# Scores in head pairs over two PSUM banks, upward FFN products in the transposes' banks, and new instruction lists for five engines' layer loop

## The chip, the cores and the metric

The program runs on all eight cores of one Trainium2 chip. Each core takes one of eight sequences and computes all of it; nothing is exchanged between cores. The metric is the device time of the slowest core, in microseconds (us). A core has five engines with an in-order instruction list each: PE (TensorE, matrix products into the PSUM banks), DVE (VectorE), ACT (ScalarE), POOL (GpSimd) and SP (SyncE, which here only starts transfers). They meet through semaphores.

## What is computed

The reference passes x (8 sequences of 256 tokens for the first block, laid out so that a core holds 512 positions of 128 features) through four blocks, each followed by a residual addition and a layer norm. The second block is the one that the change touches: six layers of windowed attention with rotary positions, and a gated FFN.

```python
for i in range(DEPTH):        # 6 layers, 16 heads of 64, windows of 32
    x = attn_layer(shift_tokens(x), Wqkv[i], q_scale[i], k_scale[i], Wo[i]) + x
    x = ffn_layer(shift_tokens(x), ln_g[i], ln_b[i], W1[i], b1[i], W2[i], b2[i]) + x

# attn_layer: q, k l2-normalised, scaled and rotated per head, then
sim = where(mask, -max, einsum(q, k of own and previous window) * 8)
out = softmax(sim) @ v @ Wo
# ffn_layer: xn = layernorm(x) * g + b;  (a, gate) = split(xn @ W1 + b1)
#            a * gelu(gate) @ W2 + b2
```

The third block is a two-layer recurrence over 512 steps, the fourth a routed mixture of experts; their code is the same before and after but for one added wait.

## The kernel before, in words

`build` runs three stages one after the other: `stage_fsmn` (the first block), `stage_layers` (the six layers) and `stage_recurrence` (the rest). A stage ends on every engine before the next begins.

`stage_layers` cuts the 512 positions into 4 units of 128; a layer and a unit make an item, 24 items in all (`ITEMS`). An item goes through all operations of a layer, and up to four items are in flight. Item i can only start when item i-4 (the same unit, one layer earlier) has ended: `shift_unit` on DVE, which makes the two parts of the shifted input, waits for `x_ffn`, which `ended` raises on DVE with the item's last addition.

The order of the work is written out by hand. Each engine has a loop over steps whose body is a list of calls; each call has a lag, and treats item step minus lag. The engine executes the list as it stands, and a wait in it holds up all that is behind it.

The operations of one item, by engine:

- PE: six products of 128x512 for q, k and v (`project`, L541, three passes each) into `bankA`; eight turns (`turn`, L571: four transposes of 128x128 into one of the two banks `bankT`), four for q and k ("t") and four for the probabilities ("p"); four quarters of scores (`scores`: a mask product L605, then four heads L608 with 64 rows each, and for three units in four a second mask product L613 and four small products L617 with the previous window's keys); two halves of the values product (`values`, L638 and L639, with 64 output columns per head, even and odd heads in turn in the two halves of the columns) into `bankO`; the output product L652; the layer norm's small products L660, L667 and L674; and the FFN's L682 (gates, into `bankW`), L694 (upward, into `bankO`) and L704 (downward).
- DVE: `rotate`, `squares`, `floors`, `maximum` (the largest score, L1077), `offset`, `invert`, half of the `normalise` calls, `copy_v`, `attended`, the layer norm's parts, `hidden`, `ended`, `shift_unit`. At the last unit of a layer it also makes the low parts of the next layer's weights (`next_weights`, L990).
- ACT: `square`, the copies out of `bankT` (`copy_qk`, `copy_p`) and `bankO` (`copy_o`), `exponentials` (L796, four heads per call), `affine` and three `gelu`.
- POOL: `root` (a power of -0.5), `add`, `norm`, the other `normalise` calls and the layer norm's root.

The quarters of the scores alternate between two banks: quarter q goes to `bankS[q % 2]`, and q % 2 is the parity of its heads, which is also the half of the 128 rows in which q and k of these heads stand:

```python
bank = bankS[q % 2]
rows = slice(q % 2 * DH, (q % 2 + 1) * DH)
need(pe, exp_done, i * NQ + q - 1)       # quarter q - 2 has been read
```

The last steps also do the entry of the recurrence (`Entry`) for its units 0 and 1: a layer norm, a second norm, a product and two tanh, some 18 small operations that follow each other over PE, ACT, DVE and POOL. `entering(s)` says in which step. After its list POOL makes the experts' third bias ready (L971 to L984).

Of the kernel before, what the change touches and what calls it, by code (L numbers as in the profile page):

```python
# [14 lines left out]
P = 128  # L15
# [108 lines left out]
class Entry:  # L124
# [222 lines left out]
def stage_layers(nc, ins, keep):  # L347
# [16 lines left out]
    LAG_S, LAG_AV, LAG_WO = 1, 2, 3  # L364
# [3 lines left out]
    with ExitStack() as ctx:  # L368
# [45 lines left out]
        bankS = [f.ps(f"bankS{i}", [P, BANK]) for i in range(2)]  # L414
# [9 lines left out]
        psUp = [quarter(bankO, k) for k in range(FCH)]  # L424
# [23 lines left out]
        def entering(s):  # L448

            u = s - (ITEMS - UNITS + LAG_WO + 1)  # L450
            return u if u in (0, 1) else None
# [4 lines left out]
        def steps():  # L456
            return range(ITEMS + LAG_WO + 1)

        def item(s, lag=0):

            return s - lag if 0 <= s - lag < ITEMS else None


        GROUPS = [("t", 1, LAG_S), ("t", 2, LAG_S), ("p", 0, LAG_AV), ("p", 1, LAG_AV),
                  ("t", 3, LAG_S), ("p", 2, LAG_AV), ("p", 3, LAG_AV), ("t", 0, 0)]

        def group(name, j, i):

            at = next(k for k, (a, b, _) in enumerate(GROUPS) if (a, b) == (name, j))
            s = i + GROUPS[at][2]  # L470
            before = sum(min(max(s - lag, 0), ITEMS) for _, _, lag in GROUPS)
            return before + sum(item(s, lag) is not None for _, _, lag in GROUPS[:at])

        def weigh(eng, done, s, q, lag):
# [5 lines left out]
            eng.wait_ge(rsum_done, i * NQ + q + 1)  # L480
# [52 lines left out]
        def _(pe):  # L533
# [10 lines left out]
            def project_qk(s, j, lag=0):  # L544
# [13 lines left out]
            def project_v(s, j, lag=0):  # L558
# [15 lines left out]
            def turn_qk(s, j, lag=LAG_S):  # L574
# [9 lines left out]
            def turn_p(s, q, lag=LAG_AV):  # L584
# [7 lines left out]
            def scores(s, q, lag=LAG_S):  # L592
# [5 lines left out]
                for j in (0, 2) if q < 2 else (1, 3):  # L598
                    pe.wait_ge(t_out, group("t", j, i) + 1)
# [3 lines left out]
                bank = bankS[q % 2]  # L603
                rows = slice(q % 2 * DH, (q % 2 + 1) * DH)
                pe.matmul(bank[:, :], keep["ident16"][:, :], keep["mask"][:, min(u, 1), :], start=True, stop=False, skip_group_check=True)  # L605
                for k in range(HQ):
                    pair = q // 2 * HQ + k
# [13 lines left out]
            def values(s, half, lag=LAG_AV):  # L621
# [8 lines left out]
                if half:  # L630

                    need(pe, h_done, i * FCH)
# [1467 lines left out]
```

## Time and profile before

| | |
|---|---|
| median of 3 runs | 1069.77 us (1069.57 to 1070.65) |
| profiled execution | 1072.86 us |
| its span on the slowest core (5) | 1071.0 us |
| spans of the eight cores | 1065.7 to 1071.0 us, granted PE clock 0.791 to 0.800 |
| first block, up to the layers' first operation | 41.4 us |
| layers | 41.4 to 672.8 us |
| recurrence and experts | 672.8 to 1071.0 us |
| busy over the span | PE 86%, DVE 81%, ACT 63%, POOL 41% |

The time of an execution is a little longer than the span of its slowest core, since it also holds the launch. Busy shares are means over stages with different limits, so the layers are read by themselves below. PE's busy time is the time in which some product is in its pipeline; how fast products follow each other is read from the distance between the starts of neighbouring rows. A granted clock of 1.00 is 2.4 GHz, and the other level is 1.2 GHz; a value between is the mean of a stretch that had both.

### The profile page before, as it was taken

The page shows a single profiled execution, that of the slowest core. Times are in us where ns is not written, and L with a number is a line of the kernel's source. Part 1 is how long each engine was busy: PE and PEld are TensorE (multiplying, and loading weights), DVE is VectorE, ACT ScalarE, POOL GpSimd, SP SyncE. Part 2 cuts the span into 40 slices and gives each one's busy share as a digit, 9 for nine tenths or more (in the row PEclk, how much of TensorE's full clock was granted, in tenths as well). Part 3 has the DMA queues.
Part 4 walks back from the last instruction along what each step waited for, and adds up shares of the span by engine and source line. Part 5 has one row for each costly group of instructions (what it writes and reads, how often), then busy time and mean ns, then how long its engine had stood idle before and what let it go on. Part 6 is the DMA issues. An engine that isn't in the chain of part 4 may idle for free. (4 is left out here: it accounts for less than half of the span.)

```text
span 1071.0 us, 37844 instructions; the slowest of 8 cores (1065.7 to 1071.0 us)
## 1 busy us (share of the span) xinstructions
PE 919.5 (86%) x14714; PEld 735.7 (69%) x14714; DVE 863.6 (81%) x3554; ACT 670.6 (63%) x2474; POOL 434.2 (41%) x366
## 2 busy tenths in 40 slices
PE   7388999999999999999999886678878877778686
PEld 3156878878887887888788675566666666666563
DVE  7288888787788878787888722799999999999765
ACT  0136878877888888788888653455455455555433
POOL 0268677766766766677767602100000000000112
PEclk9669999989999999899999979655555555555589
DMA  3202011110201121020102000100000000000000
GB/s 107 70 10 75 21 53 28 60 53 12 76 11 54 23 73 52 12 75 12 53 14 78 11 1 1 29 5 4 3 5 4 4 4 5 4 4 5 3 0 10
DMA packets 16546, 30.10 MB, mean 28 GB/s; under 512 B 4056, under 2 KB 7408, under 8 KB 16368
## 3 DMA queue, kind: packets, MB, share of 16 engines
q1 hardware_dynamic: 16368, 27.68, 9.1%
q8 instruction: 117, 1.92, 0.7%
q14 instruction: 61, 0.50, 0.2%
HBM read 21.12 MB, written 0.26 MB: 20 GB/s over the span
## 5 line engine op out<-in xcount | busy, mean ns | idle before, releaser
L1754 DVE TENSOR_SCALAR sb_rec_scaled_w<-sb_keep_lru_w,sb_rec_state 128x128 f32<-128x128 f32 x1024 | 246.5, 281 | 1.6
L796 ACT ACTIVATE sb_lay_prob<-ps_lay_bankS,sb_lay_nmax,sb_lay_rn 128x128 f32<-128x128 f32 x384 | 171.6, 468 | 2.9 <-DVE sb_lay_nmax L1088 2.4
L541 PE MATMUL ps_lay_bankA<-sb_keep_wqkv,sb_lay_xs 128*128 128x512 f32 x432 | 143.0, 442 | 26.6 <-DVE sb_keep_wqkv L990 14.8
L912 POOL TENSOR_TENSOR sb_lay_rn<-sb_lay_floor,sb_keep_power 128x8 f32<-128x8 f32 x96 | 158.0, 1646 | 6.9 <-DVE sb_lay_floor L1068 4.5
L1800 DVE TENSOR_TENSOR_SCAN sb_rec_state<-sb_rec_factor,sb_rec_state 128x2 f32<-128x2 f32 x1024 | 143.7, 160 | 12.3 <-ACT sb_rec_factor L1660 4.4
L920 POOL TENSOR_TENSOR sb_lay_rot<-sb_lay_rot,sb_lay_rotb 128x512 f32<-128x512 f32 x96 | 123.4, 1286 | 31.7 <-DVE sb_lay_rotb L1036 31.7
L608 PE MATMUL ps_lay_bankS<-sb_lay_kT,sb_lay_qT 64*128 64x128 f32 x768 | 114.8, 291 | 0.0
L608 PEld LDWEIGHTS ps_lay_bankS<-sb_lay_kT,sb_lay_qT 64*128 64x128 f32 x768 | 96.0, 193 | 27.2 <-issue 27.2
L759 ACT ACTIVATE sb_lay_sq<-ps_lay_bankA 128x512 f32<-128x512 f32 x96 | 58.3, 608 | 73.5 <-PE ps_lay_bankA L541 73.5
L481 POOL TENSOR_TENSOR sb_lay_prob<-sb_lay_prob,sb_lay_rsum 128x512 f32<-128x512 f32 x48 | 50.4, 1050 | 132.5 <-DVE sb_lay_rsum L1096 132.5
L541 PEld LDWEIGHTS ps_lay_bankA<-sb_keep_wqkv,sb_lay_xs 128*128 128x128 f32 x432 | 74.5, 200 | 40.3 <-issue 15.1
L1447 PE MATMUL ps_keep_a0even<-sb_rec_factor,sb_rec_scaled_w 128*32 128x1 f32 x2040 | 72.5, 201 | 29.5 <-ACT sb_rec_factor L1660 6.4
L1447 PE MATMUL ps_keep_a0odd<-sb_rec_factor,sb_rec_scaled_w 128*32 128x1 f32 x2048 | 73.0, 202 | 26.1 <-DVE sb_rec_scaled_w L1754 4.8
L1660 ACT ACTIVATE sb_rec_factor<-ps_keep_a0even 128x1 f32<-128x1 f32 x256 | 43.8, 171 | 74.3 <-PE ps_keep_a0even L1447 74.2
L1660 ACT ACTIVATE sb_rec_factor<-ps_keep_a0odd 128x1 f32<-128x1 f32 x256 | 43.8, 171 | 71.3 <-PE ps_keep_a0odd L1447 71.1
L1447 PEld LDWEIGHTS ps_keep_a0even<-sb_rec_factor,sb_rec_scaled_w 128*32 128x32 f32 x2040 | 51.5, 140 | 52.1 <-DVE sb_rec_scaled_w L1754 30.8
L1447 PEld LDWEIGHTS ps_keep_a0odd<-sb_rec_factor,sb_rec_scaled_w 128*32 128x32 f32 x2048 | 52.0, 141 | 48.4 <-DVE sb_rec_scaled_w L1754 33.3
L796 ACT ACTIVATION_READ_ACCUMULATOR sb_lay_prob<-ps_lay_bankS,sb_lay_nmax,sb_lay_rn 128x1 f32 x384 | 82.0, 214 | 0.0
L1077 DVE TENSOR_REDUCE sb_lay_smax<-ps_lay_bankS 128x4 f32<-128x512 f32 x96 | 65.1, 678 | 19.6 <-PE ps_lay_bankS L617 15.7
L1447 PE MATMUL ps_rec_a1odd<-sb_rec_factor,sb_rec_scaled_w 128*32 128x1 f32 x2048 | 72.3, 200 | 4.7 <-ACT sb_rec_factor L1660 4.4
L1447 PE MATMUL ps_rec_a1even<-sb_rec_factor,sb_rec_scaled_w 128*32 128x1 f32 x2040 | 72.1, 201 | 0.9 <-ACT sb_rec_factor L1660 0.5
L1730 POOL TENSOR_TENSOR sb_rec_base<-sb_keep_x,sb_keep_xn 128x256 f32<-128x256 f32 x2 | 1.7, 837 | 175.1 <-DVE sb_rec_state L1800 175.1
(348 smaller groups left out, 2231.7 us busy)
## 6 DMA issues: line engine op xcount, KB each, us to landing
sb_keep_wraw<-att_wqkv SPq DMA_DIRECT2D x36, 256.0 KB, 6.7
sb_lay_vmix<-sb_lay_vtok SPq DMA_DIRECT2D x48, 128.0 KB, 2.3
sb_lay_wo<-att_wo SPq DMA_DIRECT2D x6, 512.0 KB, 4.8
sb_lay_w<-ffn_w SPq DMA_DIRECT2D x6, 384.0 KB, 5.1
sb_keep_wraw<-moe_w SPq DMA_DIRECT2D x6, 256.0 KB, 4.5
sb_lay_w<-ffn_w SPq DMA_DIRECT2D x6, 192.0 KB, 4.9
sb_lay_scale<-att_scale SPq DMA_DIRECT2D x6, 128.0 KB, 5.9
sb_keep_lru_w<-lru_w SPq DMA_DIRECT2D x1, 576.0 KB, 7.5
```

The source lines that it names most:

```text
L481: eng.tensor_tensor(prob[:, heads, :], prob[:, heads, :], rsum[:, heads].unsqueeze(2).broadcast_to([P, HQ, P]), ALU.mult).then_inc(done, 1)
L541: last = pe.matmul(bank[:, :], xs[a][:, i % 2, :], wqkv[c][:, j, :], start=(n == 0), stop=(n == 2))
L608: last = pe.matmul(bank[:, k * P:(k + 1) * P], qT[rows, pair, :], kT[rows, pair, i % 2, :], start=False, stop=k == HQ - 1 and u == 0, skip ...
L759: act.activation(sq[:, j % 2, :], bankA[j % 2][:, :], ACT.Square).then_inc(sq_done, 1)
L796: last = act.activation(prob[:, place, :], bankS[q % 2][:, k * P:(k + 1) * P], ACT.Exp, bias=nmax[:, place:place + 1], scale=rn[:, i % 2, ...
L912: pool.tensor_tensor(rn[:, i % 2, j, :], floor[:, i % 2, j, :], keep["power"][:, 0:1].broadcast_to([P, HB]), ALU.pow).then_inc(rn_done, 1)
L920: pool.tensor_tensor(rot[:, i % 2, j, :], rot[:, i % 2, j, :], rotb[:, j % 2, :], ALU.add).then_inc(added, 1)
L1077: dve.tensor_reduce(smax[:, heads], bankS[q % 2][:, :].rearrange("p (h e) -> p h e", e=P), AX.X, ALU.max, negate=True).then_inc(smax_done, 1)
L1447: last = pe.matmul(out[m:m + COLS, :], weights[:, m:m + COLS], src, start=start, stop=stop, skip_group_check=True)
L1660: act.activation(factor[n][:, 1, t:t + 1], column(n, t), ACT.Sigmoid, scale=-1.0).then_inc(kept_scaled[n], 1)
L1754: dve.tensor_scalar(scaled_w[n][:, t % 2, :], w[:, W_HF[n], :], v[n][:, t:t + 1], None, ALU.mult).then_inc(kept_scaled[n], 1)
L1800: dve.tensor_tensor_scan(state[n][:, BEFORE:TO, t + 1], factor[n][:, :, t], state[n][:, V:TO + 1, t], 0.0, ALU.mult, ALU.add).then_inc(v_d ...
```

## The change

Four things change in `stage_layers`, and the recurrence's `act_tanh` gets a wait.

1. Scores are made in halves g instead of quarters. A half holds eight heads; the even ones stand in rows 0 to 63, the odd ones in rows 64 to 127. The products of an even and an odd head follow each other in turn, into two banks, which are now one tensor `bankS` of two banks. A half waits until all exponentials of the half before it have been read, from both banks.
2. `maximum`, `offset` and `invert` on DVE treat a half (eight heads) in one instruction instead of two.
3. The FFN's upward products go to one of the two `bankT` banks, in turn with the transposes, instead of `bankO`. Groups in these banks are counted by `group`, those copied by ACT by `copies`, and `two_before` gives the wait that frees a bank.
4. The lists of PE, ACT, DVE and POOL are in a new order, with lags counted from a common origin and up to 13. The entry of the recurrence is called with lags of its own.

```diff
     def act_tanh(self, act, u):
         act.wait_ge(self.cand_in, u + 1)
+        need(act, self.tn_done, u)
...
-        bankS = [f.ps(f"bankS{i}", [P, BANK]) for i in range(2)]
+        bankS = f.ps("bankS", [P, 2, BANK])
...
-        GROUPS = [("t", 1, LAG_S), ("t", 2, LAG_S), ("p", 0, LAG_AV), ("p", 1, LAG_AV),
-                  ("t", 3, LAG_S), ("p", 2, LAG_AV), ("p", 3, LAG_AV), ("t", 0, 0)]
+        GROUPS = [("t", 3, 7), ("p", 2, 8), ("p", 3, 8), ("t", 0, 6),
+                  ("u", 0, 9), ("t", 1, 6), ("t", 2, 6), ("p", 0, 7),
+                  ("p", 1, 7)]
...
+        def psUp(i, k):
+            return quarter(bankT[group("u", 0, i) % 2], k)
...
-                need(pe, t_out, n - 1)
+                if two_before(name, j, i):
+                    pe.wait_ge(*two_before(name, j, i))
...
-            def scores(s, q, lag=LAG_S):
+            def scores(s, g, lag):
...
-                need(pe, exp_done, i * NQ + q - 1)
+                need(pe, exp_done, i * NQ + 2 * g)
...
+                for par in range(2):
+                    pe.matmul(bankS[:, par, :], keep["ident16"][:, :], keep["mask"][:, min(u, 1), :], start=True, stop=False,
+                              skip_group_check=True)
                 for k in range(HQ):
...
+                    for par in range(2):
+                        last = pe.matmul(bankS[:, par, k * P:(k + 1) * P], qT[rows[par], g * HQ + k, :],
+                                         kT[rows[par], g * HQ + k, i % 2, :], start=False, stop=k == HQ - 1 and u == 0,
+                                         skip_group_check=True)
...
+                dve.wait_ge(s_ps, i * 2 + g + 1)
+                dve.tensor_reduce(smax[:, g * 2 * HQ:(g + 1) * 2 * HQ], bankS[:, :, :].rearrange("p b (h e) -> p (b h) e", e=P), AX.X, ALU.max,
...
+                turn_p(s, 3, 8)
+                project_qk(s, 3, 6)
+                scores(s, 1, 7)
```

On PE, in the middle of the layers, the scores of one item stand as follows. Before, each quarter (here quarter 2, then the downward product and the first of the v products) is a run of four heads into one bank:

```order
L605 MATMUL ps_lay_bankS0<-sb_keep_mask,sb_keep_ident16 128x512
L608 MATMUL ps_lay_bankS0<-sb_lay_kT,sb_lay_qT 128x128 x4
L613 MATMUL ps_lay_bankS0<-sb_keep_mask,sb_keep_ident16 32x4x32
L617 MATMUL ps_lay_bankS0<-sb_lay_kT,sb_lay_qT 32x32 x4
L704 MATMUL ps_lay_bankW<-sb_lay_h,sb_lay_w2 128x128 x3
```

Now, after the third k product (L564) and ahead of a turn (L594), the gates (L706) and the upward products into a bank of the transposes (L717), the list has half 1 in one piece:

```order
L628 MATMUL ps_lay_bankS<-sb_keep_mask,sb_keep_ident16 128x512 x2
L632 MATMUL ps_lay_bankS<-sb_lay_kT,sb_lay_qT 128x128 x8
L639 MATMUL ps_lay_bankS<-sb_keep_mask,sb_keep_ident16 32x4x32 x2
L643 MATMUL ps_lay_bankS<-sb_lay_kT,sb_lay_qT 32x32 x8
L594 MATMUL ps_keep_a0even<-sb_keep_ident,sb_lay_rot 128x128 x4
L706 MATMUL ps_lay_bankW<-sb_lay_xn,sb_lay_w1 128x128 x3
L717 MATMUL ps_keep_a0odd<-sb_lay_xn,sb_lay_w1 128x128 x3
```

Two masks, eight heads (each even one followed by an odd one), two small masks and eight small products now stand together, where there were two separate runs.

On ACT, one step of the layers around its exponentials, before. `ps_lay_bankS0` and `ps_lay_bankS1` are read in turn, with other work between:

```order
L796 ACTIVATE sb_lay_prob,sb_lay_psum<-ps_lay_bankS1,sb_lay_nmax,sb_lay_rn 128x128 x4
L807 ACTIVATE sb_lay_oT<-ps_lay_bankO 128x512
L775 ACTIVATE sb_lay_qT<-ps_keep_a0even 128x512
L796 ACTIVATE sb_lay_prob,sb_lay_psum<-ps_lay_bankS0,sb_lay_nmax,sb_lay_rn 128x128 x4
L759 ACTIVATE sb_lay_sq<-ps_lay_bankA0 128x512
L775 ACTIVATE sb_lay_qT<-ps_keep_a0odd 128x512
L775 ACTIVATE sb_lay_kT<-ps_keep_a0even 128x4x128
L796 ACTIVATE sb_lay_prob,sb_lay_psum<-ps_lay_bankS1,sb_lay_nmax,sb_lay_rn 128x128 x4
```

The same place now, from the gelus to the end of the next half:

```order
L875 ACTIVATE sb_lay_gl<-ps_lay_bankW,sb_lay_vec 128x128 x3
L800 ACTIVATE sb_lay_qT<-ps_keep_a0even 128x512
L832 ACTIVATE sb_lay_oT<-ps_lay_bankO 128x512
L821 ACT_TABLE_LOAD
L821 ACTIVATE sb_lay_prob,sb_lay_psum<-ps_lay_bankS,sb_lay_nmax,sb_lay_rn 128x128 x4
L800 ACTIVATE sb_lay_qT<-ps_keep_a0even 128x512
L821 ACTIVATE sb_lay_prob,sb_lay_psum<-ps_lay_bankS,sb_lay_nmax,sb_lay_rn 128x128 x4
...
L809 ACTIVATE sb_lay_pT<-ps_keep_a0odd 128x512
L800 ACTIVATE sb_lay_kT<-ps_keep_a0even 128x4x128
L821 ACTIVATE sb_lay_prob,sb_lay_psum<-ps_lay_bankS,sb_lay_nmax,sb_lay_rn 128x128 x8
```

The eight exponentials of half 1 have a copy between them, those of half 0 follow each other directly, and two copies out of the turns' banks stand right ahead of these.

On PE, at the end of the layers, the entry of the recurrence (L154, L167, L184, L202) stood among the transposes and scores of the last items before:

```order
L154 MATMUL ps_lay_bankA0<-sb_lay_in_total,sb_keep_centring 128x128
L652 MATMUL ps_lay_bankW<-sb_lay_oT,sb_lay_wo 128x128 x8
L571 MATMUL ps_keep_a0odd<-sb_keep_ident,sb_lay_rot 128x128 x4
L571 MATMUL ps_keep_a0even<-sb_keep_ident,sb_lay_rot 128x128 x4
L167 MATMUL ps_lay_bankA1<-sb_keep_mean,sb_lay_in_sq 128x1
L660 MATMUL ps_lay_bankW<-sb_lay_xs2,sb_keep_mean 128x128
L571 MATMUL ps_keep_a0odd<-sb_keep_ident,sb_lay_prob 128x128 x4
L571 MATMUL ps_keep_a0even<-sb_keep_ident,sb_lay_prob 128x128 x4
L184 MATMUL ps_lay_bankA1<-sb_lay_in_diag,sb_keep_ones 128x128
```

Now the last item's downward product (L727) is followed by nothing but the entry, for unit 0 and then unit 1:

```order
L154 MATMUL ps_lay_bankA0<-sb_lay_in_total,sb_keep_centring 128x128
L727 MATMUL ps_lay_bankW<-sb_lay_h,sb_lay_w2 128x128 x3
L167 MATMUL ps_lay_bankA1<-sb_keep_mean,sb_lay_in_sq 128x1
L184 MATMUL ps_lay_bankA1<-sb_lay_in_diag,sb_keep_ones 128x128
L167 MATMUL ps_lay_bankA1<-sb_keep_mean,sb_lay_in_sq 128x1
L184 MATMUL ps_lay_bankA1<-sb_lay_in_diag,sb_keep_ones 128x128
L202 MATMUL ps_lay_bankA0<-sb_keep_xn,sb_keep_lru_w 128x128
L154 MATMUL ps_lay_bankA0<-sb_lay_in_total,sb_keep_centring 128x128
L167 MATMUL ps_lay_bankA1<-sb_keep_mean,sb_lay_in_sq 128x1
```

Of the entry only the first product for unit 0 stands ahead of the last item's end.

## Rows read from the trace of the kernel before

**Rows 1.** Busy time by engine in stretches of the layers, with granted PE clock.

```profile
core 5: us, PE busy (x) PEld busy (x) DVE busy (x) ACT busy (x) POOL busy (x), PEclk, DMA share, GB/s
236.00:259.00 23.00, 23.00 (x199) 19.92 (x199) 16.26 (x44) 15.39 (x44) 14.45 (x12) 0.82 0.06 13
467.00:490.00 23.00, 23.00 (x225) 18.88 (x224) 18.38 (x53) 19.19 (x55) 16.21 (x13) 1.00 0.28 88
605.00:640.00 35.00, 26.64 (x225) 21.98 (x224) 12.37 (x37) 18.76 (x56) 7.14 (x7) 0.76 0.04 8
```

**Rows 2.** PE in one step: start, us, then line and operation.

```profile
466.18 2.05 PE L652 MATMUL ps_lay_bankW<-sb_lay_oT,sb_lay_wo 128*128 128x128 f32 x16
467.99 0.94 PE L541 MATMUL ps_lay_bankA<-sb_keep_wqkv,sb_lay_xs 128*128 128x512 f32 x3
468.76 0.60 PE L571 MATMUL ps_keep_a0odd<-sb_keep_ident,sb_lay_rot 128*128 128x128 f32 x4
...
482.13 0.38 PE L605 MATMUL ps_lay_bankS<-sb_keep_mask,sb_keep_ident 128*128 128x512 bf16 x1
482.44 1.16 PE L608 MATMUL ps_lay_bankS<-sb_lay_kT,sb_lay_qT 64*128 64x128 f32 x8
483.53 0.23 PE L613 MATMUL ps_lay_bankS<-sb_keep_mask,sb_keep_ident 128*32 128x128 bf16 x1
483.69 0.43 PE L617 MATMUL ps_lay_bankS<-sb_lay_kT,sb_lay_qT 64*32 64x32 f32 x8
484.05 0.94 PE L704 MATMUL ps_lay_bankW<-sb_lay_h,sb_lay_w 128*128 128x128 f32 x6
484.74 0.94 PE L541 MATMUL ps_lay_bankA<-sb_keep_wqkv,sb_lay_xs 128*128 128x512 f32 x3
485.61 0.39 PE L638 MATMUL ps_lay_bankO<-sb_lay_pT,sb_lay_vtok 128*64 128x96 f32 x4
...
486.88 0.96 PE L541 MATMUL ps_lay_bankA<-sb_keep_wqkv,sb_lay_xs 128*128 128x512 f32 x3
...
489.61 2.05 PE L652 MATMUL ps_lay_bankW<-sb_lay_oT,sb_lay_wo 128*128 128x128 f32 x16
```

**Rows 3.** DVE's last addition of an item (x_ffn): items 0, 5, 6, 7, 20, 23.

```profile
126.23 0.35 DVE L1163 SCALAR_TENSOR_TENSOR sb_keep_x<-ps_lay_bankW,sb_lay_vec,sb_lay_xa 128x128 f32<-128x128 f32 x1 [0.20 <-PE ps_lay_bankW L704]
...
249.69 0.35 DVE L1163 SCALAR_TENSOR_TENSOR sb_keep_x<-ps_lay_bankW,sb_lay_vec,sb_lay_xa 128x128 f32<-128x128 f32 x1 [1.39 <-PE ps_lay_bankW L704]
271.20 0.35 DVE L1163 SCALAR_TENSOR_TENSOR sb_keep_x<-ps_lay_bankW,sb_lay_vec,sb_lay_xa 128x128 f32<-128x128 f32 x1 [0.72 <-PE ps_lay_bankW L704]
294.11 0.35 DVE L1163 SCALAR_TENSOR_TENSOR sb_keep_x<-ps_lay_bankW,sb_lay_vec,sb_lay_xa 128x128 f32<-128x128 f32 x1 [1.40 <-PE ps_lay_bankW L704]
...
601.24 0.35 DVE L1163 SCALAR_TENSOR_TENSOR sb_keep_x<-ps_lay_bankW,sb_lay_vec,sb_lay_xa 128x128 f32<-128x128 f32 x1 [0.20 <-PE ps_lay_bankW L704]
...
672.17 0.35 DVE L1163 SCALAR_TENSOR_TENSOR sb_keep_x<-ps_lay_bankW,sb_lay_vec,sb_lay_xa 128x128 f32<-128x128 f32 x1 [0.58 <-PE ps_lay_bankW L704]
```

**Rows 4.** ACT: four exponentials, the copy behind them, and a table load.

```profile
333.85 0.48 ACT L796 ACTIVATE sb_lay_prob<-ps_lay_bankS,sb_lay_nmax,sb_lay_rn 128x128 f32<-128x128 f32 x1
...
335.60 0.64 ACT L775 ACTIVATE sb_lay_kT<-ps_keep_a0odd 128x512 f32<-128x512 f32 x1
...
341.39 1.28 ACT L796 ACT_TABLE_LOAD   x1
```

**Rows 5.** DVE: the groups of the maximum, over the whole span.

```profile
L1077 DVE TENSOR_REDUCE sb_lay_smax<-ps_lay_bankS 128x4 f32<-128x512 f32 x96 | 65.1, 678 | 19.6 <-PE ps_lay_bankS L617 15.7 <-PE ps_lay_bankS L608 3.9
```

**Rows 6.** The last item and the work beside it: PE, ACT, then POOL.

```profile
660.66 2.02 PE L652 MATMUL ps_lay_bankW<-sb_lay_oT,sb_lay_wo 128*128 128x128 f32 x16 [0.74 <-issue]
...
664.79 0.38 PE L667 MATMUL ps_lay_bankW<-sb_keep_mean,sb_lay_ysq 128*128 128x1 f32 x2 [0.72 <-ACT sb_lay_ysq L829]
...
667.22 0.49 ACT L840 ACTIVATE sb_lay_xn<-sb_lay_z,sb_lay_vec 128x128 f32<-128x128 f32 x1 [2.48 <-DVE sb_lay_z L1144]
...
665.95 0.29 POOL L971 CAST sb_keep_b3part<-sb_keep_b 128x128 bf16<-128x128 f32 x1
...
668.38 2.90 POOL L984 TENSOR_TENSOR sb_keep_b3pick<-sb_keep_b3part,sb_keep_own 128x128 bf16<-128x128 bf16 x8
```

More of the change, by code:

```diff
@@ L619, in scores, with values @@
                 last.then_inc(s_ps, 1)
-            def values(s, half, lag=LAG_AV):
+            def values(s, half, lag):
                 i = item(s, lag)
@@ L625, in values @@
                 u = i % UNITS
-                pe.wait_ge(t_out, max(group("p", 2 * half + k, i) for k in range(2)) + 1)
+                pe.wait_ge(t_out, max(copies("p", 2 * half + k, i) for k in range(2)) + 1)
                 pe.wait_ge(vmix_in[i % 2], 32 * (i // 2 + 1))
                 need(pe, o_out, 2 * i + half)
-                if half:
-                    need(pe, h_done, i * FCH)
                 for h8 in range(HEADS // 2):
@@ new lines, in _ @@
+                copy_qk(s, 1, 4)
+                exponentials(s, 3, 5)
+                u = entering(s, 10)
+                if u is not None:
+                    entry.act_copy(act, u)
+                copy_qk(s, 2, 4)
+                square(s, 0, 3)
+                next_weights(s, (4, 5), 4)
+                next_weights(s, (0, 1), 3)
+                u = entering(s, 11)
+                if u is not None:
+                    entry.act_tanh_tanh(act, u)
+                copy_p(s, 0, 5)
+                square(s, 1, 3)
@@ L893, in _ @@
+                copy_o(s, 0, 5)
+                copy_p(s, 2, 5)
+                square(s, 3, 3)
+                affine(s, 6)
+                u = entering(s, 10)
+                if u is not None:
+                    entry.act_tanh(act, u)
+                next_weights(s, (2, 3), 3)
+                copy_p(s, 3, 5)
         @block.gpsimd
@@ L1196, in _ @@
-                offset(s, 3, lag=LAG_S + 1)
+                u = entering(s, 11)
+                if u is not None:
+                    entry.dve_normed(dve, u)
+                offset(s, 1, 2)
+                squares(s, 3, 1)
+                u = entering(s, 10)
                 if u is not None:
                     entry.dve_floor(dve, 2 * u)
-                attended(s)
-                normalise(s, 0, lag=LAG_S + 1)
-                normalise(s, 1, lag=LAG_S + 1)
-                next_weights(s, (2, 3), lag=1)
+                invert(s, 0, 2)
@@ L1203, in _ @@
+                copy_v(s, 0, 1)
+                ended(s, 4)
+                copy_v(s, 1, 1)
+                if s - 0:
+                    shift_unit(s, 0)
+                floors(s, 3, 1)
+                normalise(s, 0, 2)
+                attended(s, 3)
+                normalise(s, 1, 2)
+                centre(s, 3)
+                u = entering(s, 10)
                 if u is not None:
                     entry.dve_diag(dve, 2 * u)
-                rotate(s, 0)
-                centre(s)
@@ L1221, in _ @@
-                diagonal(s)
-                squares(s, 2)
-                floors(s, 1)
-                maximum(s, 1)
-                scaling(s)
-                rotate(s, 2)
-                next_weights(s, (4, 5), lag=1)
-                if u is not None:
-                    entry.dve_normed(dve, u)
-                offset(s, 1)
-                hidden(s, 0)
-                hidden(s, 1)
-                floors(s, 2)
-                hidden(s, 2)
-                next_weights(s, (0, 1))
-                ended(s)
@@ L1237, in _ @@
-                rotate(s, 3)
+                rotate(s, 0, 0)
+                maximum(s, 0, 1)
+                invert(s, 1, 2)
 def stage_recurrence(nc, ins, keep):
```

380 lines of the change are left out of this document (186 added, 194 removed).

## The prediction

> **What bounds the kernel now.** I read the busy time by stretch first. In a stretch of the layers at full clock PE is busy in all 23.00 us, DVE in 18.38, ACT in 19.19 and POOL in 16.21; at the end of the layers PE has only 26.64 of 35 us [rows 1]. So PE sets the pace while items follow each other, and at the end, with no further item to fill in, the chain of one item does. I read PE's rows next, since a busy share doesn't say how densely products follow: in the step shown, the starts follow each other with no idle time between, and from one output product to the next it is 489.61 - 466.18 = 23.43 us [rows 2]. A microsecond off PE's list there is a microsecond off the step, for as long as the other engines keep up. The ends of items give the sum over steps: from item 0 to item 20 it is 601.24 - 126.23 = 475.0 us, 23.75 a step. The four steps of a layer differ (items 5, 6 and 7 end 21.5 and 22.9 us apart), and the step in which the next layer's weights come is the longest; there the granted clock is 0.82, a mean of 2.4 and 1.2 GHz [rows 1, 3].
>
> **Part 1, the scores.** A quarter takes from 482.13 to 484.05: the mask 0.31 us, eight instructions for four heads 1.09 (each product is two instructions in the trace; 136 ns each), the small mask 0.16, eight small instructions 0.36 (45 ns each): 1.92 in all [rows 2]. Four of them are 7.68 us, the rest of PE's step 15.75. The change removes no product. It moves those of even heads (rows 0 to 63) beside those of odd heads (rows 64 to 127) in two banks, so the gain exists only if PE runs the two halves of its rows together. No row of before shows that. Its bounds: none, then 136 ns stay; or full, half of the 113 ns that a full-array instruction of the same 128 columns takes (16 in 1.81 us), so 57 [rows 2]. The nearest row is the values product, where even and odd heads alternate between two halves of the columns: 32 instructions in 1.27 us. In series, by 113 ns for 128 columns, 96 and 32 columns would take 85 and 28 ns, 1.81 us in all. The ratio is 0.70 [rows 2], so different parts of the array do overlap there. 0.70 of 113 is 79 ns; I take 75, and 28 for the small ones. A half is then two masks 0.62, sixteen instructions 1.2, two small masks 0.32, sixteen small ones 0.45: 2.6 us (2.2 at the full gain, 3.84 at none). PE's step becomes 15.75 + 5.2 = 20.95, with 0.15 for small waits 21.1, against 23.43: 2.3 us less. Of each layer's four items the first unit has no small products and gains 1.96; the mean is 2.2. For 20 steps this is 44 us. I take 2 off for the steps with the weights, whose conversions keep DVE and ACT longer: **-42 us**. At full overlap it would be some 60, at none 0.
>
> The Trainium skill ("TensorE: Matmul & The Clock Gate", Part 3, The mechanism) says that weights for another row group are loaded ahead of products in flight, and that products of different tiles run at the same time, each further one only a few ns later. By that a half would take about 2.2 to 2.4 us, and the median would be between 1004 and 1011. The ratio of 0.70 above agrees in kind, for tiles of columns, and not in size.
>
> **Part 2, the wait that is new.** A half waits for all exponentials of the half before, from both banks; before, the next quarter had the other bank. By the new list the 15.75 us of PE's other work fall into some 10.4 between half 1 and half 0 and 5.4 between half 0 and the next half 1. In the 10.4 ACT needs the copy ahead, a table load 1.28, eight exponentials 2 x 1.75 and copies of 0.64 [rows 4], with DVE's maximum of two quarters, 2 x 0.68, ahead of them [rows 5]: about 9. Slack 1.4. After half 0 PE has 5.4 us until half 1, and the maximum and what follows it, the exponentials and the two copies take 5.3 to 5.4: no slack. I cost it at the 0.15 above; each microsecond more there is a microsecond per step.
>
> **Part 3, DVE and the banks.** The larger instructions of `maximum`, `offset` and `invert` read the same elements in half as many instructions; DVE has 4.6 us of slack a step before and 3 after. The upward products in the turns' banks wait by `two_before` for a copy or for `hidden` two groups earlier, and by the lists these stand far enough ahead: 0 us. Without that cover a group waits for a copy, 0.64 us [rows 4].
>
> **Part 4, the lists.** An item's chain passes `ffn_output`, `ended`, `shift_unit` and the next layer's first product, with about 0.5 us of slack when the step is 21.1; `hidden` before the downward product and the last `normalise` before its turn have none. They cost nothing in the sum; the rival below prices them. The ramp to the end of item 0 (126.23, [rows 3]) has some steps with scores on the path: **-2 us**.
>
> **Part 5, the end.** Now it is 672.8 - 601.24 = 71.6 us from the end of item 20 to the end of the layers, of which item 23 ends 0.6 before it [rows 3]. With the new lags I add up the legs from the end of item 20: 15.4 to the end of item 23's half 1 (rest of the step 4.8, a half 2.6, the gap 5.4, a half 2.6); 8.0 for maximum 1.36, the values 1.27 and their copy 0.64 that stand ahead on ACT, table load 1.28 and eight exponentials 3.5; 8.4 for what is left of copies, turns and values up to the output product (the least certain leg, an estimate from four copies of 0.64, four turns of 0.6 with their hops and the values); 11.5 from the output product to the item's last addition (672.17 - 660.66, [rows 3, 6]); and 5 for the slower clock there (0.76 granted, [rows 1]). That is 48.3. Then comes what was hidden beside item 23: the entry of units 0 and 1 in series. Half an entry is of the kind of the layer norm's stretch from its first small product to ACT's affine, 667.22 - 664.79 = 2.43 us, plus a hop; four of these are 11.2. After the last root POOL makes the third bias, 665.95 to 668.38 + 2.90, 5.3 us [rows 6], now with nothing beside it. 48.3 + 11.2 + 5.3 = 64.8: **-7 us**. If the legs overlap less, this is 0; if the entry's parts overlap with item 23 more than the list shows, -12.
>
> **The sum.** 1071.0 - 2 - 42 - 7 = 1020 us of span. The profiled execution lies 1.86 above its span, and 3.1 above the median of the runs. So the median should be 1069.8 - 51 = **1019 us**. The later stages are unchanged but for one wait that is met long before: 0.
>
> **The rivals.**
>
> Rows don't overlap (14%). The two halves of the rows share one path to their weights or to PSUM, a half takes 3.84 us and the steps stay. For it: no row of before has two row tiles next to each other, and a 64-row instruction takes 136 ns where a full one takes 113. Against it: the ratio of 0.70 in the values. Only the ramp's part and the end remain, less what waits cost: 1069.8 - 2 - 7 = 1061, from 1052 to 1066.
>
> The single pair of banks binds (13%). PE gets faster, but the chain maximum, offset, exponentials, copies between two halves doesn't. With 0.7 us more in each of the two gaps the step is 22.5: 20 x 0.95 = 19 less, with the end and the ramp 28: 1042, from 1040 to 1048. For it: the gap after half 0 has no slack. Against: a part of ACT's copies may wait where PE has other work. The Trainium skill ("TensorEngine Tiling (Array Packing)", PSUM Bottleneck) warns of this in general, that tiling makes the products faster and not the reading of PSUM.
>
> The item's chain becomes longer than four steps (7%, the other side). On DVE's list the last additions (`ended`) now stand behind `invert` of half 0, which needs all eight exponentials of that half. If these run late, `ended` is late, and with it `shift_unit` and PE's first product of the next layer, on which everything on PE queues. The price is up to eight exponentials, 3.5 us a step [rows 4]. It decides from 51 / 20 = 2.55 us a step on: there the time is that of before, at 3.5 it is 1069.8 - 51 + 70 = 1089. Against it: the exponentials of half 0 stand early on ACT, and ACT has some 3 us of slack in a step of 21.1.
>
> **How the numbers follow.** The forecast has 66%, with a range of its own of 1003 to 1034 (a half of 2.2 to 2.9 us, the end from -12 to 0). The rivals have 14, 13 and 7%. The range of 998 to 1060 leaves out the slow rival, about half of the first and the forecast's thin tail below: some 18%. Two parts in a thousand, 2 us, is about what a measurement of this kernel can tell from no change; only the edges of the first and the third rival lie within it: same 2%, slower 6%, faster 92%.
>
> **What would show it.** In PE's rows: a half of the scores from mask to last small product in 2.2 to 2.9 us, and sixteen instructions for eight heads in about 1.2. Steps of 21 us in plain stretches, with PE still busy nearly throughout and ACT and DVE at 18. Item 20 ends about 44 us earlier, at 557; the layers end near 622, the entry's products alone on PE in the last 16 us and POOL's third bias last. Wrong would be: a half of 3.8 us (rows don't overlap); PE idle ahead of the masks, ended by exponentials (the bank binds); or PE idle ahead of the first q product, ended by `shift_unit` (the chain).

## The result, and the profile after

The changed kernel takes 1016.33 us (median of 4 runs, 1015.84 to 1027.89) against 1070.0 us for the kernel before in the same comparison: a ratio of 0.952, 95% interval 0.946 to 0.959. The forecast was 1019 us, from 998 to 1060. The interval is wide because in the run of 1027.89 two cores had a lower clock and a longer span than the others.

The profiled execution took 1015.84 us, its slowest core (2) 1013.8. The stages of the two spans, cut at DVE's last additions of item 0 and item 20 and at the first operation of the recurrence (the first stretch, in which the items fill the engines, is called the ramp below):

| stretch, us | before | after | difference | forecast |
|---|---|---|---|---|
| start to the end of item 0 | 126.2 | 124.5 | -1.7 | -2 |
| item 0 to item 20, 20 steps | 475.0 | 427.5 | -47.5 | -42 |
| item 20 to the recurrence | 71.6 | 63.6 | -8.0 | -7 |
| recurrence and experts | 398.2 | 398.2 | 0 | 0 |

The rows behind it, DVE's last additions after (items 0, 20 and 23), which answer to [rows 3]:

```profile
124.48 0.34 DVE L1193 SCALAR_TENSOR_TENSOR sb_keep_x<-ps_lay_bankW,sb_lay_vec,sb_lay_xa 128x128 f32<-128x128 f32 x1
...
551.99 0.34 DVE L1193 SCALAR_TENSOR_TENSOR sb_keep_x<-ps_lay_bankW,sb_lay_vec,sb_lay_xa 128x128 f32<-128x128 f32 x1
...
597.33 0.35 DVE L1193 SCALAR_TENSOR_TENSOR sb_keep_x<-ps_lay_bankW,sb_lay_vec,sb_lay_xa 128x128 f32<-128x128 f32 x1 [0.66 <-PE ps_lay_bankW L727]
```

PE's rows around a half of the scores after (start, us, line and operation, in brackets the idle time ahead and what ended it), which answer to [rows 2]:

```profile
464.80 0.91 PE L727 MATMUL ps_lay_bankW<-sb_lay_h,sb_lay_w 128*128 128x128 f32 x6 [0.97 <-DVE sb_lay_h L1184]
...
471.10 0.39 PE L684 MATMUL ps_lay_bankW<-sb_lay_xs,sb_keep_mean 128*128 128x128 f32 x2
471.54 0.38 PE L628 MATMUL ps_lay_bankS<-sb_keep_mask,sb_keep_ident 128*128 128x512 bf16 x1
471.85 1.16 PE L632 MATMUL ps_lay_bankS<-sb_lay_kT,sb_lay_qT 64*128 64x128 f32 x16
472.94 0.28 PE L639 MATMUL ps_lay_bankS<-sb_keep_mask,sb_keep_ident 128*32 128x128 bf16 x2
473.16 0.44 PE L643 MATMUL ps_lay_bankS<-sb_lay_kT,sb_lay_qT 64*32 64x32 f32 x16
473.53 0.66 PE L594 MATMUL ps_keep_a0odd<-sb_keep_ident,sb_lay_prob 128*128 128x128 f32 x4
```

Sixteen instructions for eight heads take 472.94 - 471.85 = 1.09 us, as long as eight for four heads before [rows 2]: 68 ns each in place of 136. One of the two masks has no record here; counted from 0.22 us after the row at 471.10 (that is how far the next row stands behind the same product in the run with heads apart, below), the half takes 2.2 us.

The busy time by stretch, which answers to [rows 1]:

```profile
core 2: us, PE busy (x) PEld busy (x) DVE busy (x) ACT busy (x) POOL busy (x), PEclk, DMA share, GB/s
236.00:259.00 23.00, 21.33 (x221) 17.44 (x223) 20.34 (x49) 19.71 (x56) 18.75 (x16) 1.00 0.09 20
467.00:490.00 23.00, 21.60 (x237) 18.02 (x240) 21.41 (x52) 20.87 (x62) 17.16 (x14) 1.00 0.23 62
560.00:600.00 40.00, 29.58 (x297) 25.50 (x296) 13.81 (x43) 22.30 (x64) 6.26 (x8) 0.87 0.01 2
```

PE is no longer full, and DVE and ACT are almost as busy as PE. What PE waits for shows in its waits over 342 us, 16 items (us in total, times, longest):

```profile
PE ps_lay_bankW L676 <- DVE sb_keep_x L1193: 10.3, 12, 0.9
PE ps_lay_bankW L698 <- DVE sb_lay_diag L1166: 5.7, 16, 0.4
PE ps_lay_bankW L727 <- DVE sb_lay_h L1184: 4.9, 8, 1.0
```

All three are links of the chain through the one bank `bankW`: the output product (L676) waits for the last addition of the item before, the layer norm's spread (L698) for its diagonal, the downward product (L727) for `hidden`. Together they are 20.9 / 16 = 1.3 us per step. No wait for exponentials ahead of the masks is among them.

At the end the last item is followed by the two entries in series, then by the third bias on POOL:

```profile
609.43 0.55 POOL L176 TENSOR_TENSOR sb_lay_in_rstd<-sb_lay_in_var,sb_keep_power 128x1 f32<-128x1 f32 x1 [2.76 <-DVE sb_lay_in_var L172]
609.93 0.29 POOL L1003 CAST sb_keep_b3part<-sb_keep_b 128x128 bf16<-128x128 f32 x1
...
612.37 2.90 POOL L1016 TENSOR_TENSOR sb_keep_b3pick<-sb_keep_b3part,sb_keep_own 128x128 bf16<-128x128 bf16 x8
```

The recurrence starts at 615.58, 18.25 us after the last addition of item 23.

### The profile page after: what moved, and what is told of

Its sections match the earlier page's. It is cut to its first block and busy times, and to the rows that moved or that the text cites. A ratio compares the mean times of both kernels' runs of the same rounds, so it can differ in the third digit from the quotient of the medians.

```text
span 1013.8 us, 37535 instructions; the slowest of 8 cores (1008.3 to 1013.8 us)
## 1 busy us (share of the span) xinstructions
PE 837.4 (83%) x14665; PEld 666.3 (66%) x14714; DVE 858.1 (85%) x3410; ACT 663.4 (65%) x2474; POOL 441.3 (44%) x366
## 5 line engine op out<-in xcount | busy, mean ns | idle before, releaser
L943 POOL TENSOR_TENSOR sb_lay_rn<-sb_lay_floor,sb_keep_power 128x8 f32<-128x8 f32 x96 | 165.9, 1728 | 76.3 <-DVE sb_lay_floor L1100 72.7
L564 PE MATMUL ps_lay_bankA<-sb_keep_wqkv,sb_lay_xs 128*128 128x512 f32 x432 | 134.4, 429 | 20.1 <-DVE sb_keep_wqkv L1022 13.2
L564 PEld LDWEIGHTS ps_lay_bankA<-sb_keep_wqkv,sb_lay_xs 128*128 128x128 f32 x432 | 74.6, 195 | 33.7 <-issue 13.5
L821 ACT ACTIVATION_READ_ACCUMULATOR sb_lay_prob<-ps_lay_bankS,sb_lay_nmax,sb_lay_rn 128x1 f32 x384 | 84.6, 220 | 0.0
L1093 DVE TENSOR_REDUCE sb_lay_ss<-sb_lay_sq 128x8 f32<-128x512 f32 x96 | 64.9, 676 | 10.5 <-ACT sb_lay_sq L785 10.5
L1107 DVE TENSOR_REDUCE sb_lay_smax<-ps_lay_bankS 128x8 f32<-128x1024 f32 x48 | 58.5, 1219 | 16.1 <-PE ps_lay_bankS L643 14.4
L176 POOL TENSOR_TENSOR sb_rec_in_rstd<-sb_rec_in_var,sb_keep_power 128x1 f32<-128x1 f32 x4 | 2.2, 550 | 159.9 <-DVE sb_rec_in_var L172 159.9
L1068 DVE TENSOR_TENSOR sb_lay_rotb<-ps_lay_bankA,sb_lay_tab 128x256 f32<-128x256 f32 x192 | 71.2, 411 | 0.0
## 6 DMA issues: line engine op xcount, KB each, us to landing
sb_lay_vmix<-sb_lay_vtok SPq DMA_DIRECT2D x48, 128.0 KB, 2.3
sb_lay_scale<-att_scale SPq DMA_DIRECT2D x6, 128.0 KB, 5.2
```

The costliest lines, as they stand in the source:

```text
L564: last = pe.matmul(bank[:, :], xs[a][:, i % 2, :], wqkv[c][:, j, :], start=(n == 0), stop=(n == 2))
L821: last = act.activation(prob[:, place, :], bankS[:, q % 2, k * P:(k + 1) * P], ACT.Exp, bias=nmax[:, place:place + 1], scale=rn[:, i % 2, ...
L943: pool.tensor_tensor(rn[:, i % 2, j, :], floor[:, i % 2, j, :], keep["power"][:, 0:1].broadcast_to([P, HB]), ALU.pow).then_inc(rn_done, 1)
L1068: last = dve.tensor_tensor(rotb[:, j % 2, :].rearrange("p (h e) -> p h e", e=DH)[:, :, a:a + H2], part[:, :, c:c + H2], sin, ALU.mult)
L1093: dve.tensor_reduce(ss[:, i % 2, j, :], sq[:, j % 2, :].rearrange("p (h e) -> p h e", e=DH), AX.X, ALU.add).then_inc(ss_done, 1)
L1107: dve.tensor_reduce(smax[:, g * 2 * HQ:(g + 1) * 2 * HQ], bankS[:, :, :].rearrange("p b (h e) -> p (b h) e", e=P), AX.X, ALU.max, negate=T ...
```

## The experiments

The theory after the result: the time comes from even and odd heads running together on PE, and since then PE's list is not the only limit. The rival: the gain comes from the new lists and banks. All times are medians, ratios are to the kernel before in the same comparison. The stretches of each run (to the end of item 0; items 0 to 20; item 20 to the recurrence):

| run | us | ratio, 95% interval | stretches, us |
|---|---|---|---|
| quarters in series (f) | 1072.81 | 1.0017 (1.0005 to 1.0029) | 133.3, 467.7, 69.6 |
| heads apart (a) | 1033.22 | 0.9643 (0.9628 to 0.9658) | 127.2, 440.5, 65.0 |
| old lists (c) | 1166.24 | 1.0885 (1.0868 to 1.0902) | 130.1, 563.9, 70.8 |
| no small products (e) | 1005.40 | 0.9383 (0.9369 to 0.9398) | 124.7, 418.8, 61.3 |
| no table loads (i) | 1015.69 | 0.9495 (0.9478 to 0.9512) | 122.6, 427.7, 62.1 |
| half the squares (k) | 998.75 | 0.9329 (0.9314 to 0.9344) | 123.2, 411.6, 63.5 |
| upward products in `bankO` (g) | 1087.68 | 1.0165 (1.0148 to 1.0182) | 128.0, 495.0, 64.3 |
| early entry (d) | 1006.42 | 0.9390 (0.9373 to 0.9407) | 126.4, 427.6, 52.9 |
| early entry, three calls later (h) | 1000.68 | 0.9375 (0.9327 to 0.9422) | 125.2, 420.2, 54.1 |

**Heads apart.** The first try at undoing the pairing:

```diff
-                for k in range(HQ):
-                    for par in range(2):
+                for par in range(2):
+                    for k in range(HQ):
                         last = pe.matmul(bankS[:, par, k * P:(k + 1) * P], qT[rows[par], ...
```

> The changed kernel, but in each half the four even heads first and then the four odd ones, the small products likewise: the same products, banks, waits and lists, no two neighbours in different halves of the rows. Theory 1 (neighbours in different halves of the rows run together, and that is where the time comes from): sixteen instructions take 2.2 us in place of 1.09, sixteen small ones 0.7 in place of 0.38, so 2.9 us more on PE per step, of which up to 1.5 us goes into the waits that PE has now; 20 steps of 22.8 to 24.3 us, median 1043 to 1075. Rival (the new lists and banks make the gain, the pairing is hidden behind DVE and ACT): at most 1022.

Measured 1033.22, between the two. PE's rows say why:

```profile
461.71 0.59 PE L628 MATMUL ps_lay_bankS<-sb_keep_mask,sb_keep_ident 128*128 128x512 bf16 x2
462.23 1.71 PE L632 MATMUL ps_lay_bankS<-sb_lay_kT,sb_lay_qT 64*128 64x128 f32 x16
463.87 0.28 PE L639 MATMUL ps_lay_bankS<-sb_keep_mask,sb_keep_ident 128*32 128x128 bf16 x2
464.09 0.59 PE L643 MATMUL ps_lay_bankS<-sb_lay_kT,sb_lay_qT 64*32 64x32 f32 x16
```

The sixteen instructions take 463.87 - 462.23 = 1.64 us, not 2.2: the odd heads begin while the even ones are still under way. The half grows by 0.7 us only, so the run undoes less than half of the pairing, and its expectation was wrong in that.

**Quarters in series.** The pairing undone in full, with the masks between, and everything else as in the changed kernel:

```diff
                 for par in range(2):
                     pe.matmul(bankS[:, par, :], keep["ident16"][:, :], keep["mask"][:, min(u, 1), :], ...
-                for k in range(HQ):
-                    for par in range(2):
+                    for k in range(HQ):
                         last = pe.matmul(bankS[:, par, k * P:(k + 1) * P], qT[rows[par], ...
-                if u:
+                    if u:
...
```

> The changed kernel, but each half as two whole quarters one after the other as before: mask, even heads, small mask, even small products, then the same for the odd ones, with a full-array mask between the halves of the rows. A half then takes 3.84 us in place of 2.12. Theory 1 (the pairing carries the gain of the steps): PE's work grows by 3.1 us per step in the mean, to 23.0 of 21.4, so PE is full again, steps of 23.0 to 23.4 us, median 1052 to 1066, near the rival of the forecast in which the rows don't overlap. Rival (the new lists carry it, as the run with even and odd heads apart seemed to show): at most 1040.

Measured 1072.81: without the pairing the new lists, banks and larger DVE instructions are no faster than the kernel before. A quarter stands there as before:

```profile
466.21 0.39 PE L629 MATMUL ps_lay_bankS<-sb_keep_mask,sb_keep_ident 128*128 128x512 bf16 x1
466.53 1.16 PE L632 MATMUL ps_lay_bankS<-sb_lay_kT,sb_lay_qT 64*128 64x128 f32 x8
467.62 0.23 PE L636 MATMUL ps_lay_bankS<-sb_keep_mask,sb_keep_ident 128*32 128x128 bf16 x1
467.78 0.44 PE L639 MATMUL ps_lay_bankS<-sb_lay_kT,sb_lay_qT 64*32 64x32 f32 x8
468.14 0.55 PE L594 MATMUL ps_keep_a0odd<-sb_keep_ident,sb_lay_prob 128*128 128x128 f32 x3
```

1.93 us, twice of which is 3.86 against 2.2. PE is full again, 87.03 of 90 us:

```profile
220.00:310.00 90.00, 87.03 (x836) 73.55 (x842) 72.77 (x181) 72.82 (x212) 65.50 (x52) 1.00 0.16 45
```

So the rival falls for the kernel as a whole; what the lists do within the steps is told behind the forecast's sum below. Between this run and the changed kernel the pairing is worth 40.2 us in the steps, 8.8 in the ramp and 6.0 at the end. The expectation missed by 7 us: I had not reckoned with the ramp, which with the new lists and slow halves is 7.1 us longer than before.

**Old lists.** The other half of the question, the pairing without the new lists (scores at the places of quarters 1 and 3 of the old list):

```diff
-                need(pe, exp_done, i * NQ + q - 1)
+                need(pe, exp_done, i * NQ + 2 * g)
...
-                scores(s, 0)
...
-                scores(s, 2)
```

> The kernel before with its own lists, banks for the upward products and maximum by quarters, and one thing of the change: scores in halves, even and odd heads in turn into two banks (at the places of quarters 1 and 3; one entry operation of ACT stands one call later). Theory 1 (the pairing alone makes the gain): PE saves some 2.9 us per step, at least 2 of them arrive, median 1010 to 1032. Rival (the pairing needs the new lists, since in the old ones the maximum and the exponentials stand where quarters came in turn and wait for a whole half): at least 1060, PE idle ahead of hidden's or the exponentials' followers.

Measured 1166.24, 8.9% slower than before: the rival of this run. DVE's waits over 314 us, some 11 steps of 28.2:

```profile
DVE sb_lay_smax L1079 <- PE ps_lay_bankS L620: 54.4, 17, 4.7
DVE sb_lay_smax L1079 <- PE ps_lay_bankS L609: 13.6, 6, 2.7
```

DVE stands some 6.1 us per step ahead of a maximum whose half has not been made, with the rest of its list behind it. One placement was tried, so this prices the old lists with halves at these two places and not every order. The pairing needs lists made for it; it, not they, is where the time comes from.

**What sets the step now.** Three runs took work away from one engine each. From PE, the small masks and small products (the previous window's keys are left out):

```diff
-                if u:
+                if u < 0:
```

> The changed kernel without the small masks and small products (the previous window's keys are left out; all else is computed on what remains): 0.6 us less on PE per half for three items in four, 0.9 us per step in the mean. If PE's list still sets the step: 20 x 0.9, median 996 to 1001. If a chain over PE, DVE and ACT, in which the scores stand where PE would wait anyway, sets it: 1010 to 1017, with the time turning up as longer waits ahead of the layer norm's and the FFN's products.

From ACT, both table loads of an item:

```diff
-                act.activation(gl[:, k, :], psGate[k], ACT.Gelu, ...
+                act.activation(gl[:, k, :], psGate[k], ACT.Identity, ...
```

> The changed kernel with the identity in place of gelu (so another function is computed): ACT then needs no table loads in the layers, 2 x 1.28 = 2.56 us less on ACT per step. Theory A (the step is now set by PE's list with the waits for diag, hidden and x_ffn in it): only the wait for hidden, 0.3 us per step, can go, median 1008 to 1016. Theory B (ACT, busy 90% and waiting only for the turned tiles, sets the step as much as PE): 1 to 2.5 us per step, median 966 to 996.

From DVE, half of the sums of squares:

```diff
-                dve.tensor_reduce(ss[...], sq[...].rearrange("p (h e) -> p h e", e=DH), AX.X, ALU.add)
+                dve.tensor_reduce(ss[...], sq[...].rearrange("p (h e) -> p h e", e=DH)[:, :, 0:DH // 2], AX.X, ALU.add)
```

> The changed kernel with the sums of squares over the first 32 of each head's 64 elements (so another norm is computed): four instructions of 0.68 us on DVE per step become about 0.38, 1.2 us less of DVE's 19.5 us per step, nothing less on PE or ACT. If DVE's list sets the step: 0.5 to 1.2 us per step, median 992 to 1006. If not: 1012 to 1017.

The price on PE is two times 0.59 us (in the rows after, from the small masks at 472.94 to the end of the small products at 473.53) in three items of four. DVE's price is from its group of squares, first in the changed kernel and then in this run (mean ns of one behind the busy time):

```profile
L1093 DVE TENSOR_REDUCE sb_lay_ss<-sb_lay_sq 128x8 f32<-128x512 f32 x60 | 40.6, 676 | 6.1 <-ACT sb_lay_sq L785 6.1
...
L1093 DVE TENSOR_REDUCE sb_lay_ss<-sb_lay_sq 128x8 f32<-128x256 f32 x61 | 25.0, 410 | 6.1 <-ACT sb_lay_sq L785 6.1
```

The engines' busy time over items 0 to 20, in the changed kernel, with half the squares and without table loads:

```profile
124.48:551.99 427.51, 397.94 (x4303) 328.63 (x4342) 389.64 (x931) 383.71 (x1091) 343.32 (x265) 1.00 0.16 47
...
123.16:534.74 411.58, 395.99 (x4341) 329.06 (x4340) 365.76 (x931) 379.64 (x1091) 342.71 (x265) 1.00 0.17 49
...
122.62:550.27 427.65, 400.31 (x4343) 328.45 (x4341) 389.84 (x931) 333.91 (x1051) 343.49 (x265) 1.00 0.18 47
```

Measured per step over items 0 to 20: PE's 0.89 us gave 0.44, a half. DVE's 1.06 us by the squares alone gave 0.80; its whole busy time fell by 1.19, since some of its other instructions became shorter too (`floors` from 407 to 303 ns), so two thirds of it came back. ACT's 2.56 us gave nothing, 427.7 against 427.5 us, and PE's wait for `hidden`, which the first theory of that run let go, stayed at 4.9 us. The first result lies between its two expectations.

So the step now runs over PE and DVE in turn, and ACT, at 90% busy, has no part in it. That busy share alone would have named the wrong engine. Half and two thirds are means over four different steps: by the distances between the ends of items, the four steps of a layer became 0.6, 0, 0.6 and 0.6 us shorter without the small products, and 0.7, 2.0, -0.1 and 0.7 with half the squares. By this the second follows DVE and not PE, the third PE and not DVE.

**Upward products in `bankO`.** Part 3 of the change undone, in the new lists:

```diff
-            return quarter(bankT[group("u", 0, i) % 2], k)
+            return quarter(bankO, k)
...
+                if half:
+                    need(pe, h_done, i * FCH)
```

> The changed kernel with the upward products back in the bank of the values product, at their new place in PE's list; the second values product then waits until all three hidden parts of the item before have been read. The forecast priced the move at 0 with its cover and gave none without. Theory 1 (the move is what lets the values follow the upward products): PE waits there for three gelus and three hidden, 2 to 3 us per step less the 1.5 us that PE waits for hidden anyway, median 1025 to 1060. Rival (the wait only moves, from the downward product to the values): within 4 us of the changed kernel, 1013 to 1020.

Measured 1087.68, above both. PE's waits over 340 us, 14 steps:

```profile
PE ps_lay_bankO L664 <- DVE sb_lay_h L1185: 42.4, 14, 3.9
```

That is 3.0 us per step of waiting ahead of the second values product, and the clock in the same stretch was 0.91. Steps became 24.75 us, 3.4 more, of which the waits and the lower clock were not taken apart. No run has the move of the banks alone, in the old lists; in the new lists, with the values behind the upward products, it is worth 71 us.

**Early entry.** The entry's calls moved among the last items:

```diff
-                u = entering(s, 12)
-                if u is not None:
-                    pe.wait_ge(v_out, NV * ITEMS)
-                    entry.pe_deviation(pe, u)
                 ffn_output(s, 9)
...
+                u = entering(s, 10)
+                if u is not None:
+                    pe.wait_ge(v_out, NV * ITEMS)
+                    entry.pe_deviation(pe, u)
```

(and likewise its other calls on PE, ACT, POOL and DVE, one to five steps earlier, some at another place within the step).

> The changed kernel with the recurrence's entry for units 0 and 1 placed among the last three items' operations on every engine, in place of after the last item. If the 18.25 us from the last item's end to the end of the layers are exposed as the forecast had it, they fall to some 2 to 4, less 1 to 2 us of delay to the last items: median 1000 to 1005. Rival: the small operations hold up the in-order lists of the last items as much as they save: 1010 to 1018.

Measured 1006.42, between the two. The recurrence starts 1.3 us after the last item's end in place of 18.25, but that item ends 51.6 us after item 20 in place of 45.3: of the 17 us won, 6.3 are given back, as the entry's operations now stand among those of the last items. Both sides of the expectation were partly right.

**Three calls later.** On top of it, PE's spread, downward product and output product each one call later (and on DVE the entry's second diagonal ahead of `hidden`):

```diff
-                spread(s, 9)
                 turn_p(s, 3, 8)
+                spread(s, 9)
...
+                project_v(s, 1, 6)
                 ffn_output(s, 9)
-                project_v(s, 1, 6)
                 turn_qk(s, 1, 6)
-                output(s, 8)
                 turn_qk(s, 2, 6)
+                output(s, 8)
```

> The kernel with the early entry, and three calls of PE's list moved one to two places later, so that the layer norm's spread, the downward product and the output product stand behind work that PE can do in the meantime (and the entry's second diagonal ahead of hidden on DVE). If PE's waits for diag, hidden and x_ffn (1.3 us per step) are simply idle time in an in-order list, up to 1.3 us per step: median 980 to 998. Rival (the item's chain through the one bank of the FFN sets the step, and what is moved behind other work comes later by as much): 1000 to 1010.

Measured 1000.68, ahead of both kernels. The steps became 0.37 us shorter than in the run before it, of the 1.3 us that PE waits. Over 340 us the waits are now:

```profile
PE ps_lay_bankW L676 <- DVE sb_keep_x L1193: 9.9, 16, 0.8
PE ps_keep_a0even L594 <- POOL sb_lay_prob L504: 3.1, 9, 0.9
PE ps_keep_a0odd L594 <- POOL sb_lay_prob L504: 2.4, 8, 0.3
```

The wait for the diagonal is gone and one for POOL's normalise, of the same size, has come; the output product still waits for the last addition. What was moved behind other work came later by most of it, as the rival had it.

## Why the prediction was right, and where it was not

**What bounds.** Right for the kernel before: with PE's work per step as before (quarters in series), PE is full and the time is that of before.

**Part 1, the pairing.** The mechanism was right, and the run with quarters in series shows it. The size of a half was not: 2.6 us was forecast, with 75 ns for an instruction, from 0.70 of 113 ns by the values product, and 2.2 measured, with 68 ns, half of 136. The values product was a poor measure; that its neighbours differ in length (96 and 32 columns) may be why, but no run shows it. The Trainium skill ("TensorE: Matmul & The Clock Gate", Part 3, The mechanism) has products of different tiles run at the same time, each a few ns behind the other; here the trace agrees with its size too, 1.09 us for sixteen products as for eight. The forecast's first rival (rows don't overlap) is thereby out.

**Part 2, the new wait.** Its cost was right: PE does not wait for exponentials in plain steps. The slack of 0 that the forecast found there did not become a wait, and the rival that the single pair of banks binds did not come true. The Trainium skill's warning on reading PSUM ("TensorEngine Tiling (Array Packing)", PSUM Bottleneck) is one that no run here shows: DVE became a limit, but what was cut in the run on DVE was a reduction that does not read PSUM, so the run shows DVE's list as a limit and says nothing of the reading of the scores.

**Part 4, the lists.** This is the step that failed. "They cost nothing in the sum", with the 0.15 us for small waits of part 1, was wrong by over 1 us per step: PE waits 1.3 us. One of the three places was named as having no slack and priced at nothing all the same (`hidden` to the downward product); of `ended` the forecast followed the way to the next layer's first product and not the one through `bankW` to the next item's output product, which costs most; the diagonal ahead of the spread it did not name. A late `ended`, as in the third rival, was thus there in small, 10.3 / 16 = 0.64 us of the 2.55 at which it would have decided, but not by that rival's cause. In all 342 us DVE never waits ahead of `invert` (L1126); it comes to `ended` (L1193) late because its own list ahead of it is full. The downward product of the rows after is done at 464.80 + 0.91 = 465.71, and DVE, without a gap, goes on until 466.49:

```profile
465.83 0.18 DVE L1126 RECIPROCAL sb_lay_rsum<-sb_lay_psum 128x8 f32<-128x8 f32 x1
465.94 0.63 DVE L1084 COPY sb_lay_vtok<-ps_lay_bankA 128x512 f32<-128x512 f32 x1
466.49 0.34 DVE L1193 SCALAR_TENSOR_TENSOR sb_keep_x<-ps_lay_bankW,sb_lay_vec,sb_lay_xa 128x128 f32<-128x128 f32 x1
```

With half the squares the same wait of PE is less than half as long (over 340 us):

```profile
PE ps_lay_bankW L676 <- DVE sb_keep_x L1193: 4.7, 9, 0.5
```

The half was 0.4 us too long twice a step, the waits over 1 us too short. By these two the mean step would be about 22.0 us, an estimate from the numbers here; that it is 21.38, near the 21.65 of the forecast, comes from the steps with the weights, next. The sum was better than its terms, and that is luck.

**What the sum left out.** The step in which the weights come. In the kernel before it took 25.7 us, and twice in the 20 steps 30.3 at a lower clock (kernel before, items 4 to 5 and 0 to 1):

```profile
219.40:249.70 30.30, 28.39 (x227) 22.97 (x226) 23.56 (x56) 20.95 (x58) 19.06 (x15) 0.83 0.16 47
126.30:152.00 25.70, 23.79 (x228) 19.23 (x227) 22.98 (x56) 20.77 (x58) 18.53 (x14) 1.00 0.18 56
```

PE waits 9.6 / 5 = 1.9 us for DVE in each of the five such steps, the fast ones too (kernel before, items 0 to 20):

```profile
PE ps_lay_bankW L660 <- DVE sb_lay_xs L1113: 4.2, 5, 0.8
PE ps_lay_bankA L541 <- DVE sb_lay_rotb L1036: 4.2, 5, 0.8
PE ps_keep_a0odd L571 <- DVE sb_lay_prob L481: 1.2, 5, 0.2
```

After, the step takes 21.6 us in all five layers, at a granted clock of 1.00. By the ends of the items, the four steps of a layer went from 25.7 (30.3), 21.5, 22.9 and 23.1 us to 21.6, 20.6, 21.2 and 22.0. So the five steps with the weights gave 29.7 of the 47.5 us, 2 x 4.6 of it by the clock, and the other fifteen 17.8, which is 1.2 each; the forecast had 9 for the five and 2.2 for each of the others. With quarters in series the four steps are 23.8, 21.8, 23.8 and 24.2: the new lists, with their banks and larger DVE instructions, take 19 us off the steps with the weights and lay 11.6 on the others, and so come from 475.0 to 467.7.

**Part 5, the end.** 63.6 us against a forecast of 64.8. Item 23 ends 45.3 us after item 20 (48.3 forecast), entries and third bias take 18.25 (16.5). On the cores shown, 2 us of the 8 come from the lists and 6 from the pairing (69.6 with quarters in series).

**Part 3.** The 0 us for the banks was right with the cover and far off without it: 0.64 us was named, 3.4 us per step measured. Its slack of DVE was misread: 4.6 and 3 us a step came from a stretch of 23 us, less than a layer. Over the 20 steps DVE was busy 19.5 us a step before and after (390.70 and 389.64 us), so the larger instructions took next to nothing off its list, and 1.9 us of slack were left.

```profile
126.23:601.24 475.01, 465.46 (x4341) 385.13 (x4340) 390.70 (x1051) 389.91 (x1091) 337.15 (x266) 0.98 0.15 42
```

The forecast median of 1019 was closer to 1016.33 than its working deserves for a further reason: in spans it is 1020 against 1013.8, but the profiled execution of before lay 3.1 us above its median, that of after 0.5 below.

## What to carry to other kernels

Products that use half of the rows took no longer in pairs than alone here, with neighbours in different halves and different banks; but only an order of all engines' work that is made for the pairs lets the time come out: neither part alone was faster here. When the full engine is relieved by 10% and more, look in advance for the single bank or buffer whose chain has no slack, and put a price on each of its links. The pairing took two times 1.66 us off PE's step where an item has small products (a half of 3.86 became 2.2), and 2.0 us a step arrived in the mean of all items. Read slack from whole periods of the work, and not from a stretch that leaves out its longest step. And find the next limit by taking work from one engine at a time: of two engines at 90% busy, one gave back two thirds of what was taken from it and the other nothing.

## What the runs showed of the hardware

The same sixteen instructions of 64 rows took 1.09 us with halves of the rows in turn, 1.64 with eight of one half and then eight of the other, and 2 x 1.09 with masks and small products between: PE overlaps different halves of the rows here even where they follow each other in blocks. And the clock stayed at 2.4 GHz in the steps after although PE idles 1.3 us in each of them, in waits of at most 1 us spread over the step, while in the step of before shown above it fell to 1.2 GHz (0.50 granted from 235 to 240 us) after three waits of 0.84, 0.24 and 0.83 us within 5.5 us. On core 4 the same stretch of before stayed at 1.00 with the same waits, so the same list can go either way.
